# Selecting the first group's attention operands with a 0/1 product, and moving batch 1's rotary to POOL

## The edit

A product with a 0/1 matrix (`select`) on PE spreads the 32 rows of group 0 to 128, for queries and keys of each attention; ScalarE rounds the result (`osb`), and VectorE combines both into group 0's buffers, where before a send and a stage brought them. In the first attention batch 1's projections are placed between the first maximum products, ScalarE copies them out, and POOL does batch 1's rotary and splits. In the second attention POOL does the subtractions and batch 1's rounding. The bias exponentials get a tile of their own and stand ahead of norm 5. A key group's tile is 128 x 512 without zeros, brought by one DMA in place of four, and the second attention's score products contract over 32 rows, two row strips next to each other.

```diff
-        kg = [sb(f"kg{u}", [P, HG, T], F32R) for u in range(RING)]
+        kg = [sb(f"kg{u}", [P, T], F32R) for u in range(RING)]
...
+        bk_exp = sb("bias_k_exp", [P, TT, T])
...
-                    b, rows = ((0, slice(0, SP)), (0, slice(SP, P)), (1, slice(0, P)))[piece]
+                    b, rows = ((0, slice(SP, P)), (1, slice(0, P)))[piece]
...
-                        if i in (0, 1, GB):
-                            sp.wait_ge(att[a][f"split_w{(0, 1, GB).index(i)}"], 16 * 4)
+                        if i in (1, GB):
+                            sp.wait_ge(att[a][f"split_w{(1, GB).index(i)}"], 16 * 4)
                         done = s[f"stage{i % RING}"]
                         sp.dma_start(qg[i % RING][:].bitcast(F32),
                                      scratch[a, "q"][i * SP:(i + 1) * SP].rearrange("d r n -> (d r) n")).then_inc(done, 16)
-                        for j in range(HG):
-                            rows = slice(SP * j, SP * (j + 1))
-                            head = slice((i * HG + j) * DH, (i * HG + j + 1) * DH)
-                            sp.dma_start(kg[i % RING][rows, j, :].bitcast(F32),
-                                         scratch[a, "k"][head].rearrange("d r n -> (d r) n")).then_inc(done, 16)
+                        sp.dma_start(kg[i % RING][:].bitcast(F32),
+                                     scratch[a, "k"][i * SP:(i + 1) * SP].rearrange("d r n -> (d r) n")).then_inc(done, 16)
 
...
-                    stage(0)
-                    send(1)
                     stage(1)
-                    send(2)
+                    stage(2)
                     if v != BOUNDED:
                         stage_m(0)
+                    send(1)
                     for i in range(NG):
-                        if i + 2 < NG:
+                        if 1 <= i and i + 2 < NG:
...
+                            if i == 0:
+                                pe.wait_ge(att[a]["first"], 2)
+                            else:
+                                pe.wait_ge(s[f"stage{i % RING}"], staged(i))
...
-                        mm(ps[:, score_bank(v, e), :], kg[i % RING][:, j, kt * P:(kt + 1) * P], qg[i % RING][:],
+                        rows = slice(SP * j, SP * (j + 1))
+                        mm(ps[:, score_bank(v, e), :], kg[i % RING][rows, kt * P:(kt + 1) * P], qg[i % RING][rows, :],
                            start=True, stop=True).then_inc(s["b_raw"], 1)
...
-                    pe.wait_ge(att[a]["rot"], (8, 2)[a])
-                    pe.wait_ge(att[a]["qf"], 4)
-                    pe.wait_ge(att[a]["v_ready"], B * TT)
+                    if a == 1:
+                        pe.wait_ge(att[a]["rot"], 2)
+                        pe.wait_ge(att[a]["qf"], 4)
+                        pe.wait_ge(att[a]["v_ready"], B * TT)
                     if v != BOUNDED:
                         for p in range(LAG // 2):
                             if p == 10:
+                                if v == 0:
+                                    pe.wait_ge(s["b1_out"], 4)
                                 turn_max(0)
                             wait_max_pair(p)
                             for u in range(2):
                                 max_product(p, u)
+                            if v == 0 and 1 <= p <= 4:
+                                second_batch(p - 1)
+                            if v == 0 and p == 5:
+                                second_batch_values()
...
-                        for e in range(NE + back - 2):
+                        for e in range(1, NE + back - 2, 2):
                             i = e // 16
                             if e < NE:
+                                score(e - 1)
                                 score(e)
...
+                def second_batch(n):
+
+                    if n == 0:
+                        pe.wait_ge(s_ln, nth(4, 1))
+                        pe.wait_ge(s["rot"], 4)
+                    if n == 1:
+                        pe.wait_ge(s["v_ready"], TT)
+                    mm(ps[:, (7, 0, 1, 2)[n], :], w(("l2_q", "l2_qr", "l2_k", "l2_kr")[n]), xm[:, 1, :],
+                       start=True, stop=True).then_inc(s["qkv"], 1)
+
+                def second_batch_values():
+
+                    pe.wait_ge(s["b1_out"], 1)
+                    for t in range(TT):
+                        last = mm(ps[:, 7, t * P:(t + 1) * P], xm[:, 1, t * P:(t + 1) * P], w("l2_v"), start=True, stop=True)
+                    last.then_inc(s["v_mm"], 1)
+
+                def first_operand(t):
+
+                    src = ((xn[0:SP, 0, :], junk[0][0:SP, :]), (xn[0:SP, 0, :], qs[0:SP, 0, :]))[a][t]
+                    pe.wait_ge(s["qf"], t + 1)
+                    mm(ps[:, ((2, 3), (4, 5))[a][t], :], wt["select"][0:SP, :], src, start=True, stop=True).then_inc(s["selected"], 1)
+
                 if a == 0:
-                    for b in range(B):
-                        pe.wait_ge(s_ln, nth(4, b))
-                        if b == 0:
-                            loaded(pe, "l2_q")
-                        for n, name in enumerate(("l2_q", "l2_qr", "l2_k", "l2_kr")):
-                            if b:
-                                pe.wait_ge(s["rot"], n + 1)
-                            mm(ps[:, 4 + n, :], w(name), xm[:, b, :], start=True, stop=True).then_inc(s["qkv"], 1)
-                        for t in range(TT):
-                            last = mm(ps[:, b, t * P:(t + 1) * P], xm[:, b, t * P:(t + 1) * P], w("l2_v"),
-                                      start=True, stop=True)
-                        last.then_inc(s["v_mm"], 1)
+                    pe.wait_ge(s_ln, nth(4, 0))
+                    loaded(pe, "l2_q")
+                    for n, name in enumerate(("l2_q", "l2_qr", "l2_k", "l2_kr")):
+                        mm(ps[:, 4 + n, :], w(name), xm[:, 0, :], start=True, stop=True).then_inc(s["qkv"], 1)
+                    for t in range(TT):
+                        last = mm(ps[:, 0, t * P:(t + 1) * P], xm[:, 0, t * P:(t + 1) * P], w("l2_v"), start=True, stop=True)
+                    last.then_inc(s["v_mm"], 1)
+                    pe.wait_ge(s_lnv, nth(4, 1))
+                    for t in range(2):
+                        first_operand(t)
...
+                            if b == 1:
+                                first_operand(n % 2)
...
-            def split_pair(s, b, t, src, ready, count):
-
-                dv.wait_ge(ready, count)
-                dv.wait_ge(s["hi"], 2 * b + t + 1)
-                V.tensor_tensor(ql[t][:, b, :], src, qh[t][:, b, :].bitcast(F32), ALU.subtract).then_inc(s["lo"], 1)
-
             def attention(a):
                 s = att[a]
+                def first_operand(t):
+
+                    dv.wait_ge(s["selected_hi"], t + 1)
+                    V.scalar_tensor_tensor(out=(qg[0], kg[0])[t][:], in0=osb[t][:], scalar=v1(("q_low", "k_low")[t]),
+                                           in1=ps[:, ((2, 3), (4, 5))[a][t], :], op0=ALU.mult, op1=ALU.add).then_inc(s["first"], 1)
+
                 if a == 0:
 
-                    for b in range(B):
-                        for t in range(2):
-                            dst = xn[:, b, :] if t == 0 else junk[b][:]
-                            for n in range(2 * t, 2 * t + 2):
-                                name, turned = (("qcos", xc), ("qsin", sq), ("cos", lnv), ("sin", rstd))[n]
-                                dv.wait_ge(s["qkv"], 4 * b + n + 1)
-                                V.tensor_tensor(turned[:, b, :], ps[:, 4 + n, :], wt[name], ALU.mult).then_inc(s["rot"], 1)
-                            dv.wait_ge(s["rot"], 4 * b + 2 * t + 2)
-                            x1, x2 = ((xc, sq), (lnv, rstd))[t]
-                            V.tensor_tensor(dst, x1[:, b, :], x2[:, b, :], ALU.add).then_inc(s["qf"], 1)
-                        for t in range(2):
-                            split_pair(s, b, t, xn[:, b, :] if t == 0 else junk[b][:], s["qf"], 2 * b + t + 1)
+                    for t in range(2):
+                        dst = xn[:, 0, :] if t == 0 else junk[0][:]
+                        for n in range(2 * t, 2 * t + 2):
+                            name, turned = (("qcos", xc), ("qsin", sq), ("cos", lnv), ("sin", rstd))[n]
+                            dv.wait_ge(s["qkv"], n + 1)
+                            V.tensor_tensor(turned[:, 0, :], ps[:, 4 + n, :], wt[name], ALU.mult).then_inc(s["rot"], 1)
+                        dv.wait_ge(s["rot"], 2 * t + 2)
+                        x1, x2 = ((xc, sq), (lnv, rstd))[t]
+                        V.tensor_tensor(dst, x1[:, 0, :], x2[:, 0, :], ALU.add).then_inc(s["qf"], 1)
+                    first_operand(0)
+                    norm(4, 1)
+                    first_operand(1)
...
-                        for t in range(2):
-                            split_pair(s, b, t, (xn, qs)[t][:, b, :], s["qf"], 2 * b + t + 1)
                         values(b)
+                        if b == 0:
```

(121 more changed lines are left out.)

## The computation

```python
# layer 2
xn = layer_norm(x, norm1_g, norm1_b) * (1 + scale_msa) + shift_msa
q, k, v = split_heads(xn @ Wq), split_heads(xn @ Wk), split_heads(xn @ Wv)   # (2, 16, 512, 8)
q = q * cos + rotate_half(q) * sin
k = k * cos + rotate_half(k) * sin
x = x + gate_msa * (softmax(q @ k.T * 8 ** -0.5) @ v) @ Wo
x = x + gate_mlp * mlp(norm2(x))
# layer 3
h = _ln(x) * (s1 + 1.0) + sh1
q, k, v = split_heads(h @ qkv_w.T + bias)
q = q * rsqrt(sum(q * q, -1)) * exp(minimum(scale_mul, log(100)))
k = k * rsqrt(sum(k * k, -1))
x = x + (softmax(q @ k.T + attn_bias) @ v @ proj_w.T + proj_b) * g1
```

## Baseline

| | before |
|---|---|
| median of 3 runs | 357.67 us |
| profiled execution: time / span | 351.12 / 349.3 us |
| busy PE / VectorE / ScalarE / POOL | 288.5 / 225.9 / 228.8 / 24.5 us |
| PE's granted clock: 78 to 102 us / 102 to 180 us | 0.50 / 1.00 |
| first attention: first projection to first wave | 63.19 to 92.99 us |
| second attention: first score product | 241.25 us |

### Profiler output for the unedited kernel

The page is one execution under the profiler, slowest core; times in us unless marked ns, Lnnn a source line. Parts: engine busy times, 40 slices in busy tenths (PEclk is TensorE's granted clock), DMA queues, the critical chain, the costliest instruction groups (busy, mean ns, idle before and its releaser), DMA issues.

```text
span 349.3 us, 3981 instructions
## 1 busy us (share of the span) xinstructions
PE 288.5 (83%) x1388; PEld 120.4 (34%) x1390; DVE 225.9 (65%) x259; ACT 228.8 (65%) x353; POOL 24.5 (7%) x23
## 2 busy tenths in 40 slices
PE   8789989836687787777779979873999999997886
PEld 3556523412222222222222323332434444453332
DVE  2873231779979878979943210274999999994201
ACT  5558676330268888887876275478989898882280
POOL 9400330000000000000000001100000000000300
PEclk9999899975569999999987999996999999999999
DMA  7931900057402210220000000016842210000001
GB/s 231 423 144 27 334 1 0 12 147 249 136 0 64 62 44 21 62 61 6 3 3 0 2 0 0 0 45 195 280 142 61 62 57 6 0 2 0 0 1 67
DMA packets 11657, 25.75 MB, mean 74 GB/s; under 512 B 1968, under 2 KB 2096, under 8 KB 11120
## 3 DMA queue, kind: packets, MB, share of 16 engines
q1 hardware_dynamic: 11632, 25.43, 21.9%
HBM read 18.48 MB, written 8.91 MB: 78 GB/s over the span
## 4 chain that ended last, share of the span: by engine, by line
PE 45%; DVE 30%; ACT 14%; issue 5%; DMA 2%; SPq 2%; ACTq 0%; DVEq 0%
DVE prob L908 20%; PE ps L504 9%; PE ps L544 7%; PE ps L420 5%; ACT prob L1184 5%; PE ps L412 4%; PE ps L391 4%; PE ps L396 4%; DVE mx L839 3%; ACT lnv L1076 2%; PE ps L381 1%; ACT rstd L1078 1%; ACT mrow L1134 1%; DMA kg<-split_k 1%; PE ps L623 1%
## 5 line engine op out<-in xcount | busy, mean ns | idle before, releaser
L1184 ACT ACTIVATE prob<-ps 128x512 f32<-128x512 f32 x128 | 70.0, 595 | 25.0 <-PE ps L504 22.9
L839 DVE TENSOR_REDUCE mx<-ps 128x2 f32<-128x1024 f32 x64 | 76.8, 1221 | 13.3 <-PE ps L489 13.3
L908 DVE TENSOR_TENSOR prob<-prob,bias_k 128x2048 f32<-128x2048 f32 x32 | 70.9, 2281 | 3.6 <-ACT prob L1169 3.6
L544 PE MATMUL ps<-prob,vx 128*32 128x512 f32 x512 | 70.2, 622 | 1.3 <-DVE prob L908 1.0
L1169 ACT ACTIVATE prob<-ps 128x1024 f32<-128x1024 f32 x64 | 62.1, 1032 | 7.9 <-PE ps L527 5.2
L504 PE MATMUL ps<-qg,kg 32*128 32x512 f32 x128 | 34.3, 523 | 23.7 <-ACT prob L1184 20.8
L527 PE MATMUL ps<-qg,kg 128*128 128x512 f32 x128 | 41.2, 441 | 5.8 <-DVE vx L801 5.6
L489 PE MATMUL ps<-kg,qg 32*128 32x512 f32 x128 | 36.5, 578 | 10.2 <-DMA kg<-split_k 5.9
L1273 POOL TENSOR_SCALAR state_b<-state,gate_b 128x512 f32<-128x512 f32 x10 | 15.9, 1601 | 304.1 <-DVE state L763 304.0
L504 PEld LDWEIGHTS ps<-qg,kg 32*128 32x128 f32 x128 | 13.7, 194 | 63.4 <-ACT prob L1184 47.6
L527 PEld LDWEIGHTS ps<-qg,kg 128*128 128x128 f32 x128 | 22.4, 198 | 34.6 <-ACT prob L1169 20.6
(11 more groups left out here) (162 smaller groups left out, 297.8 us busy)
## 6 DMA issues: line engine op xcount, KB each, us to landing
qg<-split_q SPq DMA_DIRECT2D x16, 256.0 KB, 2.7
kg<-split_k SPq DMA_DIRECT2D x64, 64.0 KB, 2.3
weights<-weights_in SPq DMA_DIRECT2D x1, 2052.0 KB, 14.2
weights<-weights_in SPq DMA_DIRECT2D x1, 1536.0 KB, 9.7
bias_k<-bias_by_key SPq DMA_DIRECT2D x1, 1024.0 KB, 17.6
weights<-bias_by_query SPq DMA_DIRECT2D x1, 1024.0 KB, 4.8
split_q<-rows_q SPq DMA_DIRECT2D x2, 512.0 KB, 7.3
split_k<-rows_k SPq DMA_DIRECT2D x2, 512.0 KB, 8.2
```

Of the source, the lines that this page charges most:

```text
L544: last = mm(ps[SP * j:SP * (j + 1), out_bank(v, i // 2), :], vx[:, i, kt, j, :], prob_of(4 * n + j), start=(i % 2 == 0 and kt == 0), stop= ...
L839: V.tensor_reduce(dst, ps[:, max_bank(p):max_bank(p) + 2, :], AX.X, ALU.max).then_inc(s["a_max"], 1)
L908: V.tensor_tensor(four, four, bk_sb[kt].unsqueeze(1).to_broadcast([P, HG, T]), ALU.mult).then_inc(s["dv_biased"], 1)
L1184: A(prob_of(e), ps[:, score_bank(v, e), :], ACT.Exp).then_inc(s["b_exp"], 1)
```

## Timing with the edit

Run time went up by 1.3%.

The changed kernel took 357.89 us in the median of 20 runs (353.61 to 371.66), the kernel before 357.81 us (351.23 to 367.76). Executions of either kernel spread over more than 16 us with the clock that PE was granted; between those within 1.5% of each kernel's fastest the ratio is 1.0134 (95% interval 1.009 to 1.0177, about 4.7 us slower), but these are 5 of 20 executions before and 13 of 20 after. By the fastest of each, 353.61 against 351.23 us, the change costs 2.4 us, and by the medians nothing. So the predicted gain of 5 us is not there, and how much slower the kernel became, if at all, is not settled by the times.

The account below looks back on a forecast made before the run. Bound: the way from a norm to the first score product in each attention. 6 us gained, less 2 for batch 1's projections, plus 1 and some fraction for the clock: 5 us less, 352.7 us, range 349.5 to 356.5.

Parts of the forecast that it names:

- the predicted gain of 5 us: Whole kernel: 5 us less, giving 352.7 us; chance of being faster 0.86.
- the prologue: Before the first attention's scores: first maximum product near 72 us instead of 77.93 us, 6 us earlier.
- the price of batch 1's projections: First attention, between the first maximum products: PE briefly slower than VectorE, 1.5 to 2.5 us given back.
- 1 us back: First attention's maxima stage: shorter idle and denser PE work lift the clock sooner, about 1 us gained.
- compact keys: Key tiles without zeros: save issue time mostly off the path; no size given.
- the small terms: Way to second attention: 0.3 us lost to 0.3 us gained; bias exponentials fit ScalarE's 2.61 us idle before norm 5.
- The rival that I named: POOL ahead of batch-1 send: two-operand operations over 3 us stall wave 8, giving 359 us; chance of slower 0.09.

## Review

### Why the prediction was wrong

**The main cause.** The change took 5.7 us out of the prologue of the first attention (from batch 0's first projection to the first maximum product) and lost it again in two places, mostly to PE at 1.2 GHz. Batch 1's projections, put between the first maximum products, took 2.08 us each at the lower clock and lengthened the way from the first maximum product to the first wave of transposed scores from 15.06 to 21.60 us, 6.5 us. The score products over 32 rows left PE so little to do in the second attention that its clock fell to 1.2 GHz in mid-stage, and that stage grew from 77.05 to 80.12 us, 3.1 us. In the two profiles the sum is 6.5 + 3.1 - 5.7 = 3.9 us slower. The measured times, 357.89 against 357.81 us in the medians and 2.4 us slower by the fastest runs, show that nothing is left of the gain; they do not confirm the 3.9 us, for each stage length comes from one execution, and the one profiled after took 363.0 us.

**Right: the prologue.** I put the first maximum product 6 us earlier. It came 9.05 us after the first projection instead of 14.74 us. ScalarE's copies (0.60 and 0.69 us) and VectorE's combinations (0.75 and 0.73 us) cost the 0.6 to 0.9 us that I had put for them; the selection products took 1.12 us each.

**Wrong: the price of batch 1's projections.** For placing these projections between the maximum products I charged "1.5 to 2.5 us", and I expected 1 us back because a shorter idle and denser work would lift the clock. The projections were priced from a row at full clock (3.60 us for four), into a stage whose own row showed 0.50. The clock did fall, although the idle of PE ahead of the stage was only 1.98 us where it had been 5.92, and dense work did not lift it soon: its mean was 0.58 over 21.6 us in which PE was busy for 18.44. With eight more products in that idle, whose results nobody reads, and nothing else changed, the clock was 1.00 up to the first maximum product, a projection took 1.12 us, and the way to the first wave 16.12 us. So the order on PE cost at most 1.1 us, less than I had charged, and the clock the other 5.5. How much the eight products give back differs from execution to execution: with keys in the zero-padded tiles of before, this way went from 19.59 to 17.35 us only.

The Trainium skill, in TensorE: Matmul & The Clock Gate (Part 1), says that the low level is the default and that activity releases it. The eight products, which kept the clock at 1.00 until the stage began, agree with that; an execution of the kernel before, at 0.50 for 32 us while PE was busy for 26.49 of them, does not. The same part of the Trainium skill puts the price of the ramp at under 1% of a typical span; that is said of a kernel's first products and not of a fall in mid-kernel, which here cost one stage 5.5 us, 1.5% of the median.

**Wrong: compact keys.** For the key tile of 128 x 512 without zeros I wrote "Compact keys save issue time mostly off the path", which looked at the DMAs and put the matrix products, now over 32 rows in place of 128, at nothing. Before, the second attention was bound by VectorE, busy for 64.62 of 65 us with the clock at 1.00. Compact keys alone, in the kernel before, made it 79.46 us with two falls of the clock; the zero-padded keys of before, put back in the changed kernel, brought it back to 77.06 us with none. When every 32-row score was computed twice, the clock stayed up and the stage took 77.73 us. The four profiles with padded keys (two of the kernel before, at 351.12 and 363.15 us, and two of the changed one, at 359.88 and 370.78 us) show no fall after the first 12 us of that attention, and all three with 32-row scores issued once (356.38, 357.71 and 363.0 us) do.

**Right: the small terms.** For the way to the second attention I counted between 0.3 us lost and 0.3 us gained; its first score came 47.97 us after the end of the first softmax, against 47.79 us. The bias exponentials (2.17 us), which I had put into an idle of ScalarE ahead of norm 5, ended before that norm's first square, which still waited 0.52 us for PE.

**The rival that I named did not happen.** It was that POOL, if a two-operand operation took it over 3 us, would hold up the write of batch 1's operands to memory and so a later wave. POOL's two-operand operations took 1.27 us and its copies 0.61 us, not over 3 us; it was done with batch 1 at 91.01 us (89.75 + 1.26), before SyncE came to that write at 94.39 us.

**Left open.** What the gain of the whole would be with the clock kept up is not settled by times. The changed kernel with eight products ahead and every score of the second attention computed twice reached 348.02 us once, below every run of the kernel before, but its median was 359.28 us against 353.38 us on the same chip, and runs of one kernel spread over 16 us. In that one profile the three stages that had gained or lost (the prologue, the way on to the first wave, and the second attention) add up to 103.98 us, against 106.85 us before: 2.9 us less, so even there not the 5 us that I predicted.

### What to carry to other kernels

Price an instruction that is moved into a stage by that stage's clock, not by the row that it has now: here one projection was 0.9 us where it stood and 2.08 us where it went. Work taken off PE is not always a gain where PE is nearly as busy as the engine that bounds the stage: here the thinner load cost the clock, and PE became the bound. Look for a fall of the granted clock after such a change. Where times of one kernel spread by 5%, compare the lengths of single stages in several profiles, and take a second profile of the kernel before ahead of explaining a difference.

### What was not expected of the hardware

The lower clock can last under heavy use. In the second profile of the kernel before, PE was busy for 26.49 of the first 32 us of the first attention's waves and its clock stayed at 0.50 throughout; in the first profile of the same kernel it was back at 1.00 about 9 us after the first wave. This difference in clock moved one stage from 100.47 to 112.61 us, with VectorE's and ScalarE's busy time in it the same within 0.1 us, and makes the difference between executions of 351.12 and 363.15 us of the same program. What decides between the two is not shown.
